# Cross-attention and int8 MLP block: another order for the set-up of chunk 0

### What does this kernel compute?

```python
# x: (2, 2048, 512), ctx_1024: (2, 77, 512), 16 heads of 32
q = proj(layernorm(x), Wq, bq)
k, v = proj(ctx, Wk, bk), proj(ctx, Wv, bv)
attn = softmax(q @ k.T / sqrt(32))
x = x + tanh(g_xattn) * ((attn @ v) @ Wo.T + bo)
h = gelu(qlinear(layernorm(x), w1, b1))        # 512 -> 2048, per-tensor int8 scales
x = x + tanh(g_ffn) * qlinear(h, w2, b2)       # 2048 -> 512
```

### Which lines change?

GpSimd clears prob and neg_max together with k_hi, before the statistics of chunk 0. The statistics of chunk 0 are taken two tiles at a time, with one root for each pair. VectorE clears the padding of v after two normalizations. V of batch 1 is projected after the last scores by token, and its bias is added after the maxima. The statistics of chunk 1 stand before the first maximum, and its normalizations and transposes go where those of every other chunk are.

```diff
 transpose_max(c):
-    pe.wait_ge(v_on, B)
+    pe.wait_ge(v_on, 1)
 body, TensorE:
     project_v(0)
-    project_v(1)
...
     scores_by_token(i, 2)
-    if nxt and not first:
+    if nxt:
         transposes(i + 1, 0)
     scores_by_token(i, 3)
+    if first:
+        project_v(1)
     transpose_max(i)
-    if nxt and not first:
+    if nxt:
         transposes(i + 1, 1)
     scores_by_key(i, 0)
-    if nxt and first:
-        transposes(i + 1, 0)
     if first:
         pe.wait_ge(prob_padded, 1)
-        transposes(i + 1, 1)
+        pe.wait_ge(v_on, B)
     scores_by_key(i, 1)
 body, ScalarE:
-    if nxt and not first:
+    if nxt:
         xt_high(i + 1, 0)
     nc.scalar.copy(neg_max_t[:, :], ps[:, BC, :]).then_inc(nmt_on, 1)
-    if nxt and not first:
+    if nxt:
         xt_high(i + 1, 1)
     exponentials(i, 0)
-    if nxt and first:
-        xt_high(i + 1, 0)
     exponentials(i, 1)
...
-    if nxt and first:
-        xt_high(i + 1, 1)
     exponentials(i, 2)
 body, VectorE:
+def add_bv(b):
+    dve.wait_ge(v_mm, b + 1)
+    nc.vector.tensor_tensor(v[0:NK, b, :], ps[0:NK, BC + b, :], bv_sb[0:NK, :], ALU.add).then_inc(v_on, 1)
     if first:
-        for b in range(B):
-            (V of batch b plus its bias)
+        add_bv(0)
+        stats1(1)
     token_max(i, 0)
     q_low(i, 1)
-    if nxt and not first:
+    if nxt:
         normalize1(i + 1, 0)
     token_max(i, 1)
-    if nxt and not first:
+    if nxt:
         normalize1(i + 1, 1)
...
     token_max(i, 3)
+    if nxt:
+        xt_low(i + 1, 0)
     if first:
-        stats1(i + 1)
-        normalize1(i + 1, 0)
-        normalize1(i + 1, 1)
-    if nxt:
-        xt_low(i + 1, 0)
+        add_bv(1)
 set-up, VectorE:
-nc.vector.memset(v[64:P, :, :], 0.0).then_inc(v_padded, 1)
-stats1(0)
+first_stats(0); first_stats(1); first_mean(0); first_mean(1)
+first_stats(2); first_stats(3); first_mean(2); first_mean(3)
...
 normalize1(0, 0)
 normalize1(0, 1)
+nc.vector.memset(v[64:P, :, :], 0.0).then_inc(v_padded, 1)
 xt_low(0, 0)
 set-up, GpSimd:
+nc.gpsimd.memset(prob[64:P, :, :], 0.0).then_inc(prob_padded, 1)
 nc.gpsimd.memset(k_hi[:, :, :].bitcast(F32), 0.0).then_inc(k_zeroed, 1)
+nc.gpsimd.memset(neg_max[:, :, :], 0.0).then_inc(max_zeroed, 1)
...
-rstd_1(0)
-nc.gpsimd.memset(neg_max[:, :, :], 0.0).then_inc(max_zeroed, 1)
-pool.wait_ge(max_zeroed, 1)
-nc.gpsimd.memset(prob[64:P, :, :], 0.0).then_inc(prob_padded, 1)
-pool.wait_ge(prob_padded, 1)
+for p in range(2):
+    t2 = slice(2 * p, 2 * p + 2)
+    pool.wait_ge(ln1_aggr, 2 * p + 2)
+    nc.gpsimd.tensor_scalar(ve1[:, t2], mv1[:, t2, 1], EPS, 1.0, ALU.add, ALU.mult).then_inc(ln1_ve, 1)
+    pool.wait_ge(ln1_ve, p + 1)
+    nc.gpsimd.tensor_tensor(rstd1[:, t2], ve1[:, t2], minus_half[:, t2], ALU.pow).then_inc(ln1_rstd, 1)
```

More of the change, by code:

```diff
@@ L695, in stats1 @@
                 def stats1(c):
-                    if not is_step(c, 0):
-                        dve.wait_ge(x_in, 16 * c)
-                        apart(dve)
+                    dve.wait_ge(x_in, 16 * c)
+                    apart(dve)
                     for t in range(TT):
-                        if is_step(c, 0):
-                            dve.wait_ge(x0_in[t], 16)
                         nc.vector.bn_stats(st1[:, t, :], x1[:, tile(c, t), :]).then_inc(ln1_stats, 1)
@@ L707, in stats1, with first_stats, first_mean @@
                         nc.vector.bn_aggr(mv1[:, t, :], st1[:, t, :]).then_inc(ln1_aggr, 1)
+                def first_stats(t):
+                    dve.wait_ge(x0_in[t], 16)
+                    nc.vector.bn_stats(st1[:, t, :], x1[:, t, :]).then_inc(ln1_stats, 1)
+                def first_mean(t):
+                    dve.wait_ge(ln1_stats, t + 1)
+                    nc.vector.bn_aggr(mv1[:, t, :], st1[:, t, :]).then_inc(ln1_aggr, 1)
                 def tile(c, t):
@@ L716, in normalize1 @@
                     if is_step(c, 0):
-                        dve.wait_ge(ln1_rstd, 1)
+                        dve.wait_ge(ln1_rstd, t // 2 + 1)
                     elif t == 0:
-                        dve.wait_ge(ln1_rstd, c + 1)
+                        dve.wait_ge(ln1_rstd, c + 2)
                     if not is_step(c, 0) or t >= 2:
@@ L735, in q_low @@
                                                    ALU.subtract).then_inc(q_lo_on, 1)
+                def add_bv(b):
+                    dve.wait_ge(v_mm, b + 1)
+                    nc.vector.tensor_tensor(v[0:NK, b, :], ps[0:NK, BC + b, :], bv_sb[0:NK, :], ALU.add
+                                            ).then_inc(v_on, 1)
                 def token_max(c, m):
@@ L847, in body @@
                         dve.wait_ge(v_in, 48)
-                        for b in range(B):
-                            dve.wait_ge(v_mm, b + 1)
-                            nc.vector.tensor_tensor(v[0:NK, b, :], ps[0:NK, BC + b, :], bv_sb[0:NK, :], ALU.add
-                                                    ).then_inc(v_on, 1)
+                        add_bv(0)
+                        stats1(1)
                     token_max(i, 0)
                     q_low(i, 1)
-                    if nxt and not first:
+                    if nxt:
                         normalize1(i + 1, 0)
                     token_max(i, 1)
-                    if nxt and not first:
+                    if nxt:
                         normalize1(i + 1, 1)
@@ L862, in body @@
                     token_max(i, 3)
-                    if first:
-                        stats1(i + 1)
-                        normalize1(i + 1, 0)
-                        normalize1(i + 1, 1)
                     if nxt:
                         xt_low(i + 1, 0)
+                    if first:
+                        add_bv(1)
                     if prev:
@@ L925, in body @@
                         nc.vector.reciprocal(wmax[:, 2:3], sh.sw1[:]).then_inc(w1max_on, 1)
-                nc.vector.memset(v[64:P, :, :], 0.0).then_inc(v_padded, 1)
-                stats1(0)
+                first_stats(0)
+                first_stats(1)
+                first_mean(0)
+                first_mean(1)
+                first_stats(2)
+                first_stats(3)
+                first_mean(2)
+                first_mean(3)
                 dve.wait_ge(ident_in, 16)
@@ L956, in _ @@
                 nc.gpsimd.memset(eps_t[:], EPS).then_inc(half_set, 1)
+                pool.wait_ge(half_set, 2)
+                nc.gpsimd.memset(prob[64:P, :, :], 0.0).then_inc(prob_padded, 1)
+                pool.wait_ge(prob_padded, 1)
                 nc.gpsimd.memset(k_hi[:, :, :].bitcast(F32), 0.0).then_inc(k_zeroed, 1)
-                pool.wait_ge(half_set, 2)
+                nc.gpsimd.memset(neg_max[:, :, :], 0.0).then_inc(max_zeroed, 1)
                 def rstd_1(c):
@@ L963, in rstd_1 @@
                     nc.gpsimd.tensor_scalar(ve1[:], mv1[:, :, 1], EPS, 1.0, ALU.add, ALU.mult).then_inc(ln1_ve, 1)
-                    pool.wait_ge(ln1_ve, c + 1)
+                    pool.wait_ge(ln1_ve, c + 2)
                     nc.gpsimd.tensor_tensor(rstd1[:], ve1[:], minus_half[:], ALU.pow).then_inc(ln1_rstd, 1)
```

### What did one profiled run look like?

How to read it: one execution, slowest core, us unless ns; L and a number is a source line. 1 busy time by engine, 2 the same in 40 slices (tenths; PEclk the granted TensorE clock), 3 DMA queues, 4 the chain that set the end, 5 groups by cost and what they waited for, 6 DMA issues and landing times. The chain is left out here.

```text
span 648.1 us, 9655 instructions
## 1 busy us (share of the span) xinstructions
PE 581.1 (90%) x3259; PEld 328.9 (51%) x3283; DVE 485.6 (75%) x695; ACT 335.2 (52%) x408; POOL 189.3 (29%) x158
## 2 busy tenths in 40 slices
PE   2987869999999999999989883999999969999997
PEld 1663444655756656567565561444444424444443
DVE  6567893886888978888767687588999778974361
ACT  1316238355264462733626227787877669554440
POOL 4006227323150242411503030000000807813373
PEclk9997979999999999999999986899999989999999
DMA  9850000350010010100101018577776969789753
GB/s 303 317 218 2 0 1 2 130 196 1 0 65 0 2 66 1 66 1 0 65 1 66 1 65 316 197 282 291 275 276 259 385 263 365 286 326 373 246 219 129
DMA packets 37185, 98.15 MB, mean 151 GB/s; under 512 B 2720, under 2 KB 3488, under 8 KB 32544
## 3 DMA queue, kind: packets, MB, share of 16 engines
q1 hardware_dynamic: 37152, 97.72, 40.0%
HBM read 55.77 MB, written 41.94 MB: 151 GB/s over the span
## 5 line engine op out<-in xcount | busy, mean ns | idle before, releaser
L1140 PE MATMUL ps<-h_sb,w_q 128*128 128x512 bf16 (+1 forms) x500 | 116.5, 385 | 2.5 <-ACT h_sb L1169 1.7
L1392 PE MATMUL ps<-w_q,h_q 128*128 128x512 bf16 x438 | 96.3, 379 | 0.5
L1140 PEld LDWEIGHTS ps<-h_sb,w_q 128*128 128x128 bf16 x512 | 49.6, 99 | 58.4 <-issue 5.0
L980 POOL TENSOR_TENSOR c_lo<-c_sb,c_hi 128x512 fp32r<-128x512 f32 x32 | 41.3, 1300 | 127.2 <-ACT c_hi L570 127.2
L1472 POOL TENSOR_TENSOR xo<-xo,b2s 128x512 f32<-128x512 f32 x32 | 56.4, 1795 | 61.1 <-DMA xo<-x_dram 42.7
L605 ACT ACTIVATE q_hi<-ps,bq_sb 128x512 fp32r<-128x512 f32 x32 | 22.0, 688 | 95.6 <-PE ps L338 95.6
L1392 PEld LDWEIGHTS ps<-w_q,h_q 128*128 128x128 bf16 x448 | 43.8, 98 | 52.9
L1184 ACT ACTIVATE xo<-ps,b1s,sc 128x1024 f32<-128x1024 f32 x48 | 57.9, 1205 | 18.7 <-PE ps L1140 17.3
L1256 DVE TENSOR_REDUCE hmax<-xo 128x1024 f32 (+1 forms) x48 | 57.2, 1212 | 11.7 <-ACT xo L1184 11.7
L557 ACT ACTIVATE prob<-ps 77x1024 f32<-77x1024 f32 x64 | 61.7, 1012 | 8.2 <-PE ps L380 8.2
L741 DVE TENSOR_REDUCE neg_max<-ps 128x16 f32<-128x1232 f32 x32 | 45.9, 1434 | 17.9 <-PE ps L349 17.9
(11 more groups left out here) (132 smaller groups left out, 1079.8 us busy)
## 6 DMA issues: line engine op xcount, KB each, us to landing
h_dram<-xo SPq DMA_DIRECT2D x48, 512.0 KB, 2.7
h_sb<-h_dram SPq DMA_DIRECT2D x16, 1024.0 KB, 11.2
x_dram<-x SPq DMA_DIRECT2D x8, 1024.0 KB, 3.9
xo<-x_dram SPq DMA_DIRECT2D x8, 1024.0 KB, 4.8
x<-h_dram SPq DMA_DIRECT2D x8, 1024.0 KB, 7.9
x<-in_x SPq DMA_DIRECT2D x7, 1024.0 KB, 5.1
out<-xo SPq DMA_DIRECT2D x7, 1024.0 KB, 4.5
x<-in_w_t SPq DMA_DIRECT2D x1, 4096.0 KB, 16.3
```

The source lines that it names most:

```text
L980: nc.gpsimd.tensor_tensor(c_lo[:, g, :], c_sb[:, g, :], c_hi[:, g, :].bitcast(F32), ALU.subtract).then_inc(c_lo_on, 1)
L1140: mm = nc.tensor.matmul(ps[:, 2 * (m % 2) + s, :], w1_q[:, k, m * P:(m + 1) * P], xq_t[:, one(2 * j + s), k, :], start=(k == 0), stop=(k = ...
L1392: mm = nc.tensor.matmul(ps[:, 4 * s + t, :], h_q[:, s, m, t * P:(t + 1) * P], w2_q[:, m, :], start=(m == 0), stop=(m == MF - 1))
```

### How long did it take before?

| what | value |
|---|---|
| median of 3 runs | 648.56 us (648.52 to 649.35) |
| profiled execution, its own time | 649.93 us |
| its span in the trace | 648.1 us |
| mean granted TensorE clock | 0.963 of full speed |
| TensorE busy | 581.1 us, 90% |
| VectorE busy | 485.6 us, 75% |
| ScalarE busy | 335.2 us, 52% |
| GpSimd busy | 189.3 us, 29% |
| first scores by token of chunk 0 | 35.70 us from the start |
| second scores by key of chunk 0 | 55.41 us |
| first q projection of chunk 1 | 67.01 us |

### What was predicted before the run?

In the first 67 us TensorE was taken to be starved by short chains through VectorE, ScalarE and GpSimd. Terms 3.9 + 1.5 - 0.4 - 0.6 + 4.0 = 8.4 us gave 640.2 us, range 637.6 to 643.4 us.

### Faster or slower?

New time over old: 0.9885, so faster.

The changed kernel takes 642.06 us, the median of four runs (640.81 to 643.57), beside 648.8 us for the kernel before in the same comparison (648.52 to 649.35, four runs). The ratio is 0.9885, with a 95% interval of 0.9866 to 0.9905: 7.5 us faster, between 6.2 and 8.7. The profiled executions took 640.81 and 649.93 us, with spans of 639.0 and 648.1 us, so the two traces lie 9.1 us apart. That is more than the ratio gives: the trace of the changed kernel is of its fastest execution, and that of the kernel before is of one slower than all four of the comparison.

The account below looks back on a forecast made before the run.

Parts of the forecast that it names:

- V of batch 1: Chunk 0 before the maxima: half of V's 7.03 us leaves, returning ahead of their transposes; about 1.5 us saved.
- The clearing: Set-up: about 3.4 us of the 4.46 us of two VectorE normalizations is GpSimd clearing prob.
- The set-up as a whole: K projection starts near 13.5 us instead of 17.45 us, with prob cleared first and roots in pairs; 3.9 us saved.
- The transposes of chunk 1: Between first and second scores by key: only the exponentials remain, 2.0 us for 6.0; 4.0 us saved, 0.6 us lost earlier.
- The step that failed: First 67 us: saved microseconds reach the end; wo split and w1 maxima on VectorE shift with the exponentials, setting chunk 1's start.
- The rival way to be slower: Before the first maximum: chunk 1's statistics start near 38, not 26 us; costs 12 us, giving 652 us; slower overall 0.05.

### Why the prediction came out right, and which step failed

The forecast was 640.2 us, in a range of 637.6 to 643.4 us, from 648.56 us before. The changed kernel took 642.06 us: 7.5 us faster by the ratio, where 8.4 us were forecast.

The main cause of the gain is that the gated bias of the output projection (the bias times the tanh of the gate) comes 9.22 us sooner (54.64 to 45.42 us), because the chain of work ahead of it in chunk 0 got shorter. From that instruction the kernel runs on a fixed chain: eight additions on GpSimd (12.2 us), 5.6 to 5.9 us until GpSimd's all-reduce over w1's maximum starts, then VectorE's statistics of chunk 2, which the rest of chunk 1 follows. Beside the kernel before and the changed one, six variants with parts of the change or one instruction moved were traced. From the gated bias to the statistics of chunk 2 it took 19.04 to 19.33 us in all eight traces, and from there to the transposed maxima of chunk 1 16.24 to 16.26 us in seven of them. The statistics of chunk 2 came 9.15 us sooner, so did the transposed maxima of chunk 1, and the two traces end 9.1 us apart.

- **The clearing.** The prediction said that 3.4 of the 4.46 us of two normalizations were GpSimd clearing prob beside them. With the clearing moved and nothing else, the pair took 1.00 us, and the kernel was 3.1 us faster (2.0 to 4.1). By the Trainium skill, page "SBUF — State Buffer", section "Who interferes with whom", GpSimd and a VectorE operation in a two-port mode, which a tensor_scalar such as the normalization can enter, exclude each other for the whole instruction, while a VectorE operation with at most one input in SBUF outside those modes does not contend. The trace agrees on both: the second normalization waited out the clearing, and the first statistics kept their 0.69 us beside it.
- **The set-up as a whole.** Forecast was a K projection 3.9 us sooner. It started 3.63 us sooner (17.45 to 13.82 us). The first q projection behind it came 4.28 us sooner, because the K projection took 5.31 us and not 5.96 us. That 0.65 us is luck: the same 32 matmuls took 5.31 to 6.26 us in the eight traces, 5.31 to 6.07 us with the new set-up and 5.69 to 6.26 us with the old one. The whole set-up part without the rest brought the first q projection from 23.14 to 19.37 us, 3.77 us, of which 2.67 us are the clearing and 1.1 us the roots in pairs.
- **V of batch 1.** Forecast was 1.5 us up to the transposed maxima, less 0.4 us for the statistics of chunk 1 ahead of the first maximum. The stretch from the first q projection to the transposed maxima shrank by 1.69 us, and the statistics cost nothing: the first maximum moved from 13.33 to 9.91 us behind the first q projection, by the whole 3.42 us of V. As the worth of this part by itself 1.5 us was too small. With V moved alone the kernel was 2.7 us faster (1.8 to 3.6), and the second scores by key came 4.63 us sooner, because VectorE's statistics and normalizations behind the last maximum moved with it (3.72 us) and the transposes of chunk 1 ran faster (0.91 us). V and the statistics shortened one chain there and overlap by 1.05 us.
- **The transposes of chunk 1.** Forecast was that the gap between the first and the second scores by key shrinks from 6.0 to 2.0 us, less 0.6 us for a transpose ahead of the first. The gap shrank from 5.96 to 2.10 us, and the transpose cost 0.38 us. The first scores by key themselves took 1.17 us in place of 1.76 us. The sum had no term for that 0.6 us. It is TensorE's clock, whose granted share over these scores was 1.00 and not 0.59.
- **The sum at the second scores by key** was thus 10.05 us, not 8.4 us. Of the 1.65 us between them, 0.65 us are the length of the K projection, 0.6 us the speed of the first scores by key, and 0.4 us the statistics that cost nothing. The other terms were off by 0.14 to 0.27 us each and cancel.
- **The step that failed** is the one that turns the sum into a time: a microsecond saved in the first 67 us reaches the end, because the split of wo and the maxima of w1 on VectorE shift with the exponentials and set chunk 1. They did set its start, which came 9.89 us sooner. They do not set what follows: VectorE was done and waited 2.72 us for GpSimd's all-reduce (1.97 us before), and 0.75 us of the gain was given back. The additions had gained less from the start, because the tanh of the gate ran 1.07 us ahead of the second scores by key before and 0.25 us ahead of them now. With the tanh of the gate taken ahead of the exponentials, the all-reduce of the changed kernel came 2.81 us sooner behind the first q projection, though VectorE's maximum came only 1.11 us sooner, and the time was 637.55 us. This shows that GpSimd's chain was the limit.
- **The rival way to be slower**, x of chunk 1 landing with w1 near 38 us, did not happen: the statistics of chunk 1 began at 26.11 us, right behind the bias of V.

The mechanism of a shorter chunk 0 held, and its main terms were right to within 0.3 us. That the time came out near the forecast is in part luck, as the 1.25 us of the K projection and the first scores by key stood in no term and covered the chain that was missed. The rest of the distance between 9.1 us in the traces and 7.5 us in the ratio is spread between executions: the changed kernel's runs span 2.8 us, and its trace is of the fastest of them. From the transposed maxima of chunk 1 to the end the eight traces take 556.7 to 558.4 us, whatever was changed ahead of it.

### What carries over to other kernels?

Put GpSimd's clearings beside VectorE's statistics, which they left at 0.69 us here, and not beside its normalizations, which they held up by 3.46 us. Read a VectorE operation that is several times longer than its twins as one that waits. When stages are shifted, follow every engine's chain to where they meet again: here VectorE, 92% busy from 45 to 62 us of the changed kernel, was ready 2.7 us before GpSimd, which is 29% busy over the kernel before. Terms found as gaps on one engine do not tell what each part is worth alone, for two parts may shorten the same chain.

### What did the runs show of the hardware that was not expected?

- **The all-reduce starts late.** In every trace GpSimd's all-reduce began 5.60 to 5.88 us after its last addition, with no instruction between, even where w1's maximum had been ready for 3.1 us (the kernel with only the statistics of chunk 1 moved). The Trainium skill, page "GPSIMD Engine Reference", section "Instruction dispatch", gives about 6 us for the first call of a freshly loaded kernel, with no visible instruction; the length agrees, but that it is this load was not tested.
- **TensorE ran at its lower clock behind some waits and not behind others.** With the statistics moved alone, and with V and the statistics moved but the old set-up, TensorE had waited 3.18 and 3.03 us in chunk 1. The next matmuls took 0.63 us, not 0.40 us, the level of 1.2 GHz and not 2.4 GHz; the granted clock was 0.74 and 0.83 in those 10 us. Behind 2.41 us, in the changed kernel, they took 0.40 us and it stayed at 1.00. The last wait alone does not tell the two apart: behind the same 1.53 to 1.54 us ahead of the transposed maxima of chunk 1, four transposes took 1.12 us in four traces and 0.66 us in the other four. Where the matmuls slowed for a whole projection, the transposed maxima of chunk 1 came 0.92 us later relative to the statistics of chunk 2; where for part of one, not at all.
- **The same work has two lengths.** From the transposed maxima of chunk 1 to those of chunk 7 the eight traces take either 252.3 or 253.5 to 253.8 us. The longer ones are those in which the maxima of chunk 1 were transposed at the lower clock. Why the clock falls there in one trace and not in another stays open.
